# A fused attention and expert kernel: choice and placing of tokens moved within VectorE's slot

## The diff under test

Only VectorE's order of work changes; no operation is added or removed. `route` now runs at the beginning of its slot, in turn with the gates and what follows them (up to the first sum of squares). `place` now follows `read_ranks` directly, in turn with the residual. The inverse root keeps only `first_context` beside it. In slot 38 the plan of the tiles stands with `place`. In a slot that both chooses and places (36 and 37), `route` ends before the ranks are read. The functions `gates`, `residual` and `weights` hold the lines that stood in the slot before.

```diff
--- before.py
+++ after.py
@@ -980,56 +980,96 @@
                         yield True
                     gate_collapse(a, 0)
 
+                def gates():
+
+                    if has_a:
+                        dve.wait_ge(q["v_copied"], 2 * a + 2)
+                        st.mark(v.tensor_tensor(gate[0:N], vg[0:N, :, D:], m.gate_bias[0:N].unsqueeze(1).to_broadcast([N, PAIR, 2 * HEADS]), ALU.add))
+                        gate_added = st.n
+                    if ok(0, SLOTS):
+                        dve.wait_ge(h_loaded[s % 2], 32 * (s // 2 + 1))
+                        st.mark(v.bn_stats(stats[0:N, 0, 0], h[0:N, s % 2, 0]))
+                        yield True
+                    if has_a:
+                        dve.wait_ge(st.sem, gate_added)
+                        st.mark(v.tensor_tensor(gate[0:N], gate[0:N], was[:, NQK:NV2].rearrange("n (b h) -> n b h", b=PAIR), ALU.mult))
+                        gate_added = st.n
+                        yield True
+                    if ok(0, SLOTS):
+                        st.mark(v.bn_stats(stats[0:N, 0, 1], h[0:N, s % 2, 1]))
+                        yield True
+                    if has_a:
+                        dve.wait_ge(st.sem, gate_added)
+                        v.tensor_copy(gate_q[0:N], gate[0:N, :, 0:HEADS].unsqueeze(3).to_broadcast([N, PAIR, HEADS, HD])).then_inc(q["gate_q_ready"], 1)
+                        yield True
+                        v.tensor_tensor(gate[0:N, :, HEADS:], gate[0:N, :, HEADS:], ln_undo[0:N, a % RING].unsqueeze(2).to_broadcast([N, PAIR, HEADS]),
+                                        ALU.mult).then_inc(q["gate_ready"], 1)
+                        yield True
+                        dve.wait_ge(q["gate_ready"], a + 1)
+                        if late(a, 1):
+                            dve.wait_ge(q["col_done"], 2 * a)
+                        for b in range(PAIR):
+                            ins = v.tensor_tensor(
+                                v_pad[0:N, b, :, 0:3:2, :], vg[0:N, b, 0:D].rearrange("n (j u d) -> n j u d", u=2, d=HD),
+                                gate[0:N, b, HEADS:].rearrange("n (j u) -> n j u", u=2).unsqueeze(3).to_broadcast([N, HALF, 2, HD]), ALU.mult)
+                            if b == PAIR - 1:
+                                ins.then_inc(q["vgate_ready"], 1)
+                            yield True
+
+                def residual():
+
+                    if ok(1, SLOTS):
+                        dve.wait_ge(q["x1T_hi"], s)
+                        v.tensor_tensor(x1T[:, (s - 1) % 2, :, 1], xT_ps, x1T[:, (s - 1) % 2, :, 0], ALU.subtract).then_inc(q["x1T_lo"], 1)
+                        yield True
+                    if has_o:
+                        dve.wait_ge(q["wo_done"], o + 1)
+                        dve.wait_ge(q["h_again_loaded"], 32 * (o + 1))
+                        if late(o, 2):
+                            dve.wait_ge(q["x2_ready"], o - 1)
+                            dve.wait_ge(out_stored[o % 2], 16 * (o // 2))
+                        v.tensor_tensor(h2[0:N, o % 2], bV[0:N, :].rearrange("n (b d) -> n b d", b=PAIR), h_again[0:N],
+                                        ALU.add).then_inc(q["h2_ready"], 1)
+                        yield True
+                        dve.wait_ge(q["h2_ready"], o + 1)
+                        for b in range(PAIR):
+                            st.mark(v.bn_stats(stats[0:N, 1, b], h2[0:N, o % 2, b]))
+                            yield True
+                    if has_p:
+                        sum_squares(0)
+                        yield True
+
+                def weights():
+
+                    if ok(1, SLOTS):
+                        dve.wait_ge(q["w_hi_ready"], s)
+                        v.tensor_tensor(m.w_ffn_lo[:, bass.ds(s - 1, 1)].rearrange("p o c -> p (o c)"), w_stage[:, (s - 1) % 2],
+                                        m.w_ffn_hi[:, bass.ds(s - 1, 1)].rearrange("p o c -> p (o c)"), ALU.subtract).then_inc(q["w_lo_ready"], 1)
+                        yield True
+
+                def one_after_other(*chains):
+
+                    for chain in chains:
+                        yield from chain
+
                 if has_o:
                     gate_collapse(o, 1)
-                if has_a:
-
-                    dve.wait_ge(q["v_copied"], 2 * a + 2)
-                    st.mark(v.tensor_tensor(gate[0:N], vg[0:N, :, D:], m.gate_bias[0:N].unsqueeze(1).to_broadcast([N, PAIR, 2 * HEADS]), ALU.add))
-                if ok(0, SLOTS):
-                    dve.wait_ge(h_loaded[s % 2], 32 * (s // 2 + 1))
-                    st.mark(v.bn_stats(stats[0:N, 0, 0], h[0:N, s % 2, 0]))
-                if has_a:
-                    st.settle()
-                    st.mark(v.tensor_tensor(gate[0:N], gate[0:N], was[:, NQK:NV2].rearrange("n (b h) -> n b h", b=PAIR), ALU.mult))
-                if ok(0, SLOTS):
-                    st.mark(v.bn_stats(stats[0:N, 0, 1], h[0:N, s % 2, 1]))
-                if has_a:
-                    st.settle()
-                    v.tensor_copy(gate_q[0:N], gate[0:N, :, 0:HEADS].unsqueeze(3).to_broadcast([N, PAIR, HEADS, HD])).then_inc(q["gate_q_ready"], 1)
-                    v.tensor_tensor(gate[0:N, :, HEADS:], gate[0:N, :, HEADS:], ln_undo[0:N, a % RING].unsqueeze(2).to_broadcast([N, PAIR, HEADS]),
-                                    ALU.mult).then_inc(q["gate_ready"], 1)
-                    dve.wait_ge(q["gate_ready"], a + 1)
-                    if late(a, 1):
-                        dve.wait_ge(q["col_done"], 2 * a)
-                    for b in range(PAIR):
-                        ins = v.tensor_tensor(
-                            v_pad[0:N, b, :, 0:3:2, :], vg[0:N, b, 0:D].rearrange("n (j u d) -> n j u d", u=2, d=HD),
-                            gate[0:N, b, HEADS:].rearrange("n (j u) -> n j u", u=2).unsqueeze(3).to_broadcast([N, HALF, 2, HD]), ALU.mult)
-                    ins.then_inc(q["vgate_ready"], 1)
-                if ok(1, SLOTS):
-                    dve.wait_ge(q["w_hi_ready"], s)
-                    v.tensor_tensor(m.w_ffn_lo[:, bass.ds(s - 1, 1)].rearrange("p o c -> p (o c)"), w_stage[:, (s - 1) % 2],
-                                    m.w_ffn_hi[:, bass.ds(s - 1, 1)].rearrange("p o c -> p (o c)"), ALU.subtract).then_inc(q["w_lo_ready"], 1)
+                if s in choose_in:
+                    dve.wait_ge(q["lg_read"], sum(choose_in[s]))
+                    choice = [route(*choose_in[s])]
+                else:
+                    choice = []
                 if s in place_in:
+                    in_turn(st, *choice, one_after_other(gates(), weights()))
                     read_ranks(*place_in[s])
-                if ok(1, SLOTS):
-                    dve.wait_ge(q["x1T_hi"], s)
-                    v.tensor_tensor(x1T[:, (s - 1) % 2, :, 1], xT_ps, x1T[:, (s - 1) % 2, :, 0], ALU.subtract).then_inc(q["x1T_lo"], 1)
-                if has_o:
-
-                    dve.wait_ge(q["wo_done"], o + 1)
-                    dve.wait_ge(q["h_again_loaded"], 32 * (o + 1))
-                    if late(o, 2):
-                        dve.wait_ge(q["x2_ready"], o - 1)
-                        dve.wait_ge(out_stored[o % 2], 16 * (o // 2))
-                    v.tensor_tensor(h2[0:N, o % 2], bV[0:N, :].rearrange("n (b d) -> n b d", b=PAIR), h_again[0:N],
-                                    ALU.add).then_inc(q["h2_ready"], 1)
-                    dve.wait_ge(q["h2_ready"], o + 1)
-                    for b in range(PAIR):
-                        st.mark(v.bn_stats(stats[0:N, 1, b], h2[0:N, o % 2, b]))
-                if has_p:
-                    sum_squares(0)
+                    plan = []
+                    if s == TOTAL - 1:
+                        dve.wait_ge(q["qkT_done"], 2 * SLOTS)
+                        plan = [plan_tiles(nc, m, st, qn[:].rearrange("p b c -> p (b c)"),
+                                           [t[:, g].rearrange("p b c -> p (b c)") for t in (qk4, h) for g in range(2)], q["planned"])]
+                    in_turn(st, place(*place_in[s]), *plan, residual())
+                else:
+                    in_turn(st, *choice, one_after_other(gates(), weights(), residual()))
                 st.settle()
                 if ok(0, SLOTS):
                     for b in range(PAIR):
@@ -1055,15 +1095,6 @@
                 chains = []
                 if ok(0, SLOTS) or has_p or has_o:
                     chains.append(inverse_sqrt(nc, st, q["inv_ready"], now, squares[0:N], inv_t[0:N]))
-                if s in choose_in:
-                    dve.wait_ge(q["lg_read"], sum(choose_in[s]))
-                    chains.append(route(*choose_in[s]))
-                if s in place_in:
-                    chains.append(place(*place_in[s]))
-                if s == TOTAL - 1:
-                    dve.wait_ge(q["qkT_done"], 2 * SLOTS)
-                    chains.append(plan_tiles(nc, m, st, qn[:].rearrange("p b c -> p (b c)"),
```

(1 more changed line is left out.)

## The computation

```
h = concatenate([patches @ W, txt], axis=1)
a = layernorm(layernorm(h)) * ln_w + ln_b
q, k = l2norm(split_heads(a @ Wq)), l2norm(split_heads(a @ Wk)); v = split_heads(x @ Wv)   # x = layernorm(h)
modulation = sigmoid((q @ k.T - THRESH) * SHARP) * gate_q * gate_k
h = h + (modulation @ v) @ Wo + bo
xt = layernorm(h); logits = xt @ Wg; gates = softmax(logits)
idx1 = argmax(gates); mask1 = one_hot(idx1)
idx2 = argmax(where(mask1 > 0, -inf, logits)); mask2 = one_hot(idx2)
pos1 = rank of the token among those of expert idx1 (a cumulative sum); pos2 likewise, behind all of mask1
xe[idx1, pos1] += xt; xe[idx2, pos2] += xt
ye = gelu(xe @ W1[e] + b1[e]) @ W2[e] + b2[e]
out = h + ye[idx1, pos1] * w1 + ye[idx2, pos2] * w2    # w = gate / (gate1 + gate2 + 1e-9)
```

## The kernel as it stood

| what | value |
|---|---|
| time, median of 3 | 1265.84 us (1265.48 to 1267.79) |
| profiled execution: time, span | 1266.23 us, 1264.4 us |
| granted TensorE clock, mean | 0.963 |
| PE, DVE, ACT, POOL busy over the span | 1163.7, 884.5, 582.1, 442.9 us |
| 311.0 to 327.4 us (a placing slot): PE, DVE busy | 16.40, 15.09 us |
| an operation of the inverse root; the `cT` product inside it | 0.23 us; 0.36 us |
| an operation of `route`; of `place` | 0.19 to 0.22 us; 0.13 to 0.54 us |
| GpSimd's last 14 scatters | begin 590.29 to 608.71 us, each 0.30 us behind the one before |

### Its profile

How to read it: one execution, slowest core, us unless ns; L and a number is a source line. 1 busy time by engine, 2 the same in 40 slices (tenths; PEclk the granted TensorE clock), 3 DMA queues, 4 the chain that set the end, 5 groups by cost and what they waited for, 6 DMA issues and landing times.

```text
span 1264.4 us, 37849 instructions
## 1 busy us (share of the span) xinstructions
PE 1163.7 (92%) x12272; PEld 966.0 (76%) x12273; DVE 884.5 (70%) x3019; ACT 582.1 (46%) x1191; POOL 442.9 (35%) x354
## 2 busy tenths in 40 slices
PE   6479999999999999993399999999999999999886
PEld 5357777777777777773288888888888888888764
DVE  6768888898989898977355666655566655566553
ACT  4246666666666666651133333333333333333332
POOL 0000005060606060626344444544444544444432
PEclk9779999999999999995599999999999999999999
DMA  8312233343434243211123223233223223223221
GB/s 272 113 56 82 88 88 89 88 90 89 91 90 92 89 91 99 52 42 27 51 44 45 44 49 50 46 50 47 45 46 50 47 49 50 45 43 50 43 32 25
DMA packets 78793, 84.65 MB, mean 67 GB/s; under 512 B 25856, under 2 KB 68928, under 8 KB 78560
## 3 DMA queue, kind: packets, MB, share of 16 engines
q1 hardware_dynamic: 51856, 52.83, 15.3%
q0 software_dynamic: 25024, 28.79, 14.6%
q10 hardware_dynamic: 1808, 1.64, 0.4%
HBM read 52.76 MB, written 30.37 MB: 66 GB/s over the span
## 4 chain that ended last, share of the span: by engine, by line
PE 42%; issue 3%; DMA 3%; DVE 2%; ACT 1%; POOL 1%; POOLq 0%; ACTq 0%; DVEq 0%
PE bY L1246 21%; PE bH L1263 19%; PE bX L1230 2%; DMA x<-xln_rows,from_id 1%; DMA out_rows<-y,to_id 1%; DVE act_hi L1333 1%; ACT act_f L1286 1%; DVE y L1345 0%; DVE act_lo L1334 0%; POOL out_rows L1195 0%; POOL x L1204 0%; POOLq L1119 0%; DVEq L1160 0%; DVE xT L1327 0%; ACTq L1286 0%
## 5 line engine op out<-in xcount | busy, mean ns | idle before, releaser
L1286 ACT ACTIVATE act_f<-bH,b 128x256 f32<-128x256 f32 (+1 forms) x472 | 190.1, 454 | 391.4 <-PE bH L1263 381.3
L1263 PE MATMUL bH<-xT,w_ffn_hi 128*128 128x256 bf16 (+1 forms) x1888 | 301.7, 266 | 5.8 <-issue 4.0
L872 POOL DMA_INDIRECT table_rows<-entry,slot_i x128 | 152.2, 1189 | 414.2 <-issue 209.1
L1195 POOL DMA_INDIRECT out_rows<-y,to_id x109 | 180.5, 1656 | 290.9 <-DVE y L1345 125.3
L1263 PE MATMUL bH<-xT,w_ffn_lo 128*128 128x256 bf16 (+1 forms) x944 | 249.7, 266 | 0.0
L1246 PE MATMUL bY<-w_ffn_hi,act_hi 128*128 x872 | 238.2, 273 | 4.1 <-DVE act_lo L1334 2.8
L1246 PE MATMUL bY<-w_ffn_hi,act_lo 128*128 x872 | 237.7, 273 | 0.0
L1246 PE MATMUL bY<-w_ffn_lo,act_hi 128*128 x872 | 237.7, 273 | 0.0
L1333 DVE CAST act_hi<-act_f 128x512 bf16<-128x512 f32 (+1 forms) x236 | 95.3, 404 | 187.4 <-ACT act_f L1286 187.1
L1263 PEld LDWEIGHTS bH<-xT,w_ffn_hi 128*128 x1888 | 174.6, 98 | 33.5 <-issue 8.3
L1334 DVE TENSOR_TENSOR act_lo<-act_f,act_hi 128x512 bf16<-128x512 f32 (+1 forms) x236 | 153.8, 652 | 8.1
(11 more groups left out here) (211 smaller groups left out, 2019.1 us busy)
## 6 DMA issues: line engine op xcount, KB each, us to landing
w_stage<-in_w_ffn SPq DMA_DIRECT2D x32, 512.0 KB, 4.5
out_rows<-h SPq DMA_DIRECT2D x32, 204.0 KB
xln_rows<-x SPq DMA_DIRECT2D x32, 204.0 KB
h<-in_txt SPq DMA_DIRECT2D x32, 154.0 KB
h_again<-in_txt SPq DMA_DIRECT2D x32, 154.0 KB
pat<-in_patches SPq DMA_DIRECT2D x12, 384.0 KB, 5.2
table_rows<-entry,slot_i POOLq DMA_INDIRECT x128, 2.9
x<-xln_rows,from_id POOLq DMA_INDIRECT x109, 2.8
```

The costliest lines, as they stand in the source:

```text
L872: nc.gpsimd.indirect_dma_start(dram["table"], bass.IndirectOffsetOnAxis(ap=slot_i[0:N, b, i:i + 1], axis=0), entry[0:N, b, i, :], None).th ...
L1195: nc.gpsimd.indirect_dma_start(dram["out"], bass.IndirectOffsetOnAxis(ap=to_id[:, k % 2, h:h + 1], axis=0), y[:, k % 2, h], None, compute_ ...
L1263: mm = nc.tensor.matmul(bH[b][:, f * TILE:f * TILE + P * row_parts(u)], lhs, xT[:, at, p, kc, 0:P * row_parts(u)], start=i == 0, stop=i == ...
L1286: ins = nc.scalar.activation(act_f[:, 2 * b + f, cols], bH[b][:, f * TILE:f * TILE + P * row_parts(u)], ACT.Gelu, bias=m.b1[:, bass.ds(e * ...
```

## Timing with the edit

The kernel now needs 1.3% more time.

| | before | after |
|---|---|---|
| time, median of 6 runs | 1265.66 us (1264.43 to 1267.79) | 1281.38 us (1278.15 to 1286.40) |
| ratio, 95% interval | | 1.0128 (1.0103 to 1.0153) |
| span of the profiled execution | 1264.4 us | 1280.1 us |
| granted TensorE clock, mean | 0.963 | 0.959 |
| first transpose of the expert stage begins | 619.41 us | 637.20 us |

What follows compares the result with a forecast made beforehand. The prediction took TensorE as the bound in the steady part, VectorE close behind. It summed 1265.8 us before, 4 us steady loss and 1.2 us at the end to 1271.0 us, and predicted 1270.5 us, between 1264.5 and 1274.5.

Steps and rivals of the forecast that it cites:

- its first: Steady part: TensorE bounds the kernel, VectorE close behind; qn is on time with nothing to spare in the slots that place.
- That time leaves the root but is not saved: Inverse root: loses 1.0 us (choice) and 1.6 us (placing); around the residual they cost 2.0 and 2.9 us, less 0.6 us.
- The loss in the steady part: Six full pairs and one half pair of choosing and placing slots: later qn costs about 5.8 us, of which 4 us believed.
- The end: Last slots: choice and placing no longer interleave, 5.3 us instead of 3.1; 0.8 us comes back, 1.2 us reaches the end.
- The strongest way to be not slower: Placing slots: placing hides in the projection wait, qn comes earlier, at most 1.1 us of stall goes; about 1265 us.

## Afterwards

### Why the direction was right and the size was not

The forecast was 1270.5 us, slower by 0.4%; measured were 1281.38 us, slower by 1.28%, outside of the range.

**The main cause of the measured outcome is a load of expert weights that came late for ScalarE, a term that the prediction did not have.** ScalarE copies one expert weight chunk per slot, ahead of a sigmoid that TensorE needs. Before the change ScalarE waited at most 1.6 us for the load, and the most that this cost was 0.6 us. In the kernel after one load took 9.0 us from its issue to the copy instead of 5.0, ScalarE waited 5.1 us, TensorE stood for 3.7 us, and its clock then was at half for about 11 us: 8.8 us from one load. Issued earlier, behind the load of h_again instead of behind the wait for x1, the loads cost no wait in either order, and the slowdown shrank from 15.7 us to 7.7 us (1268.36 against 1260.68 us). So about 8 us, half of the slowdown, is this, and 7.7 us is VectorE's order itself (the two differences are from different chips, with intervals of some 3 us each). The step of the prediction that failed is its first: it took TensorE as the bound with VectorE alone close behind, and put ScalarE's wait for its load, and what a gap does to TensorE's clock, at nothing without a reason.

**That time leaves the root but is not saved** was right. The root alone was estimated at 3.0 us and took 3.1 us, against 4.6 us with the placing beside it. A chain of dependent 0.23 us operations advances by 0.27 us at best; independent small operations issued in between advance by some 0.14 us and hide in one another's time. Taken out of there and put around the residual they lengthened the way to `qn`, which TensorE transposes first in its next slot.

**The loss in the steady part** was put at 4 us and was 4.2 us with the early load (the sum over six placing slots), but its terms were off in both directions, so the agreement is in part luck. Forecast was a `qn` that is 0.4 us later in a choosing slot and 0.7 us in a placing one; it was 0.1 and 0.9 us later. The choosing slots, put at 0.2 us of loss each, lost nothing, and four of the placing slots lost 0.7 us each, the others 1.0 and 0.4. The sum also left out a cost of the new code: gates, residual and statistics now go through `in_turn`, which waits between operations that were issued back to back before. That makes `qn` 0.5 us later in slots that neither choose nor place, where it costs nothing, and in placing slots too: with the choice alone moved, and the placing where it was, `qn` came 0.5 us later there and a placing slot lost 0.2 us. So about half of the 0.9 us is these waits and not the placing. A kernel without them was not run.

**The end** was put at 1.2 us and was 3.4 us. Two steps failed. The slot ahead of the last choice and placing (slot 35) was to give 0.8 us back; its choice ran one operation ahead of the residual and then stood behind the residual's wait for TensorE, since VectorE runs its operations in order and a wait in one chain holds up all. That made the way from the residual to x2's shift 1.3 us longer (6.9 instead of 5.6 us). And choice and placing one after the other took 5.9 us instead of the 5.3 us assumed (3.1 us interleaved). With the choosing and placing from slot 35 on put back, the experts began 5.0 us earlier against the projection of slot 34 than in the kernel after.

**The strongest way to be not slower**, that the placing hides in the wait for the projection and `qn` comes earlier, did not happen: the wait for the projection shrank from 22.6 to 5.0 us, and 5.8 us more of idle time ahead of the same operation has no releaser in the profile, but `qn` still came later.

What stays open is why the load took longer. An earlier start of the scatters isn't needed: with the scatters held back to their old place the kernel took 1293.26 us and stalled at another slot. Nor is the placing, as the kernel with only the choice moved stalled twice in its profile. The Trainium skill, DMA: Bandwidth & Descriptors, section Issuing engines are not separate DMA queues, says that transfers of all issuing engines interleave on the same 16 DMA engines; the traces agree so far as the long loads are those of the two slots after a placing, when GpSimd scatters: up to 6.4 us before the change and up to 9.6 us in the changed orders, where those of other slots landed after 3.6 to 5.3 us. (Issued early, the loads took 5.6 to 7.9 us and nobody waited.) Part of the 4.0 us more may be SyncE: ahead of each of the four longest waits of ScalarE one of its issues took 1.1 to 2.6 us, in the kernel after that of the load itself (2.41 us instead of 0.36). Which slots stall differs from profile to profile, the runs of one changed kernel lie up to 21 us apart, and the kernel before, too, had runs up to 1275 us on one chip.

### What to carry to other kernels

Before an engine's order is changed, list what every other engine has in front of the operations that the bottleneck needs, loads above all: a load that is waited for, even if the wait of 1.6 us costs only 0.6, is a load without slack. Issue it as early as its buffer allows; here that alone took 4 us off the kernel before, and brought the changed one from 1.0128 to 1.0036 of it. When operations are put into an interleaving helper, count the waits that it adds to them. Small independent operations are cheapest between the steps of a long dependent chain, and a chain that may wait for another engine is a bad partner for one that need not.

### What was unexpected of the hardware

- A gap of 3.7 us on TensorE cost 8.8 us, since the granted clock went to 0.50 behind it. Even gaps of 1.03 and 1.31 us, in the kernels with one part of the change, stood ahead of slow stretches (0.59 over 11 us, 0.61 over 13 us) and delays of 5.5 and 6.4 us, while gaps of 1.16 and 1.17 us in two others left the clock at 1.00 and went with 1.5 us each. No run tells what makes the difference.
- Issuing the load that came late took SyncE 2.41 us, against 0.36 us for the same load in the kernel before. In the long stall of the kernel with the placing alone, another load's issue took 2.64 us; ahead of the long waits with the choice alone moved and with the scatters held an issue took 1.76 and 1.12 us. In the first two of these stretches the instruction queue had a packet under way; whether that is the reason was not tested. The two issues, first after, then before:

```profile
326.87 2.41 SPq L568 DMA_DIRECT2D w_stage<-in_w_ffn  x1
```
```profile
324.95 0.36 SPq L568 DMA_DIRECT2D w_stage<-in_w_ffn  x1
```
